# Order of DVE's work in the half slots of an expert layer: W1's low parts between the sums, W2's at the end

**Profile.** The page is one execution under the profiler, slowest core; times in us unless marked ns, Lnnn a source line. Parts: engine busy times, 40 slices in busy tenths (PEclk is TensorE's granted clock), DMA queues, the critical chain, the costliest instruction groups (busy, mean ns, idle before and its releaser), DMA issues.

```text
span 460.5 us, 9043 instructions
## 1 busy us (share of the span) xinstructions
PE 430.9 (94%) x3414; PEld 391.7 (85%) x3414; DVE 370.0 (80%) x524; ACT 313.0 (68%) x577; POOL 188.1 (41%) x123
## 2 busy tenths in 40 slices
PE   2889999989999799999999999999999999999995
PEld 1766656437899699999999999999999999999995
DVE  3843976594489799799989979998997999885997
ACT  6872404374944569678977968797786879686465
POOL 3010699790000315583654556365485622231000
PEclk9999999999999899999999999999999999999999
DMA  8354341021000777587767857776785876303805
GB/s 287 110 162 150 97 195 46 21 71 47 0 2 2 255 289 268 174 280 278 269 224 231 311 178 275 281 268 219 241 297 192 268 283 243 104 34 108 271 1 183
DMA packets 28225, 83.08 MB, mean 180 GB/s; under 512 B 3525, under 2 KB 18446, under 8 KB 21398
## 3 DMA queue, kind: packets, MB, share of 16 engines
q1 hardware_dynamic: 24006, 71.49, 45.3%
q0 software_dynamic: 3744, 10.23, 6.0%
q10 hardware_dynamic: 432, 0.79, 0.5%
HBM read 72.78 MB, written 9.31 MB: 178 GB/s over the span
## 4 chain that ended last, share of the span: by engine, by line
PE 62%; DVE 8%; issue 2%; ACT 1%; DVEq 0%
PE psum L1170 30%; PE psum L1155 24%; PE psum L1148 4%; PE psum L1150 2%; PE psum L1184 2%; DVE h_lo L1282 1%; DVE odd L1402 1%; DVE scratch L1265 0%; DVE w L1242 0%; ACT h_hi L1058 0%; DVE odd L1399 0%; DVE odd L1396 0%; DVE x_split L1257 0%; DVE w_lo L1247 0%; DVE hrow L1494 0%
## 5 line engine op out<-in xcount | busy, mean ns | idle before, releaser
L994 POOL DMA_INDIRECT xs<-rows_d,sources x39 | 67.1, 1722 | 81.7 <-PE psum L1184 41.5
L1001 POOL DMA_INDIRECT ys_d<-y,places x39 | 64.1, 1644 | 85.8 <-DVE y L1298 79.1
L1170 PE MATMUL psum<-w,h_hi 128*128 128x256 f32 x464 | 83.8, 284 | 3.3 <-DVE h_lo L1282 3.3
L1155 PE MATMUL psum<-x_split,w 128*128 128x256 f32 x576 | 71.4, 283 | 3.6 <-issue 2.3
L1282 DVE TENSOR_TENSOR h_lo<-scratch,h_hi 128x1024 fp32r<-128x1024 f32 (+1 forms) x64 | 68.3, 1072 | 8.0 <-ACT h_hi L1058 6.4
L1170 PEld LDWEIGHTS psum<-w,h_hi 128*128 128x128 f32 x464 | 71.5, 191 | 3.7 <-issue 3.7
L1155 PEld LDWEIGHTS psum<-x_split,w 128*128 128x128 f32 x576 | 69.2, 188 | 5.2 <-issue 3.0
L1170 PE MATMUL psum<-w,h_lo 128*128 128x256 f32 x232 | 65.3, 281 | 0.0
L1170 PE MATMUL psum<-w_hi,h_hi 128*128 128x256 f32 x208 | 59.8, 287 | 0.0
L1170 PE MATMUL psum<-w_hi,h_lo 128*128 128x256 f32 x208 | 58.8, 283 | 0.0
L1170 PE MATMUL psum<-w_lo,h_hi 128*128 128x256 f32 x208 | 58.8, 283 | 0.0
(11 more groups left out here) (216 smaller groups left out, 909.3 us busy)
## 6 DMA issues: line engine op xcount, KB each, us to landing
raw<-in_W_dram SPq DMA_DIRECT2D x28, 1024.0 KB, 5.1
odd<-in_W_dram SPq DMA_DIRECT2D x24, 1024.0 KB, 5.2
image<-in_x_dram SPq DMA_DIRECT2D x6, 768.0 KB, 7.4
rows_d<-hrow SPq DMA_DIRECT2D x4, 512.0 KB, 2.9
raw<-ys_d SPq DMA_DIRECT2D x8, 256.0 KB, 4.4
odd<-ys_d SPq DMA_DIRECT2D x8, 256.0 KB, 6.4
image<-in_x_dram SPq DMA_DIRECT2D x4, 384.0 KB, 6.6
b_rows<-in_b_dram SPq DMA_DIRECT2D x1, 1152.0 KB
```

The lines of the kernel that those rows point to most:

```text
L994: pool.indirect_dma_start(xs[:, u % 2, j, :], None, rows_d, bass.IndirectOffsetOnAxis(ap=sources[:, tile:tile + 1].bitcast(U32), axis=0)). ...
L1001: pool.indirect_dma_start(ys_d, bass.IndirectOffsetOnAxis(ap=places[:, tile:tile + 1].bitcast(U32), axis=0), y[:, u % 2, j, :], None).then ...
L1155: mm = pe.matmul(to, w[wpar][:, c, i], x_split[:, par, part, c, :], start=(n == 0 and c == 0), stop=(n == 2 and c == 1))
L1170: mm = pe.matmul(RB[:, 0:M] if last and j else G2[par][:, j * M:(j + 1) * M], h[:, par, ic, j * P:(j + 1) * P], w[wpar][:, ic, :], start=( ...
```

**Old kernel.**

| What | Value |
|---|---|
| time, median of three runs | 463.68 us |
| profiled execution: time, span | 462.3 us, 460.5 us |
| busy over the span: PE, DVE, ACT, POOL | 94%, 80%, 68%, 41% |
| busy from 163 to 407 us (the slots): PE, DVE, ACT | 240.66, 218.75, 191.72 us of 244.00 |
| granted TensorE clock in that stretch | 1.00 of full speed |
| PE's idle time before g1 of full slots and shared units (L1155), 160 to 408 us | 9.5 us |

**Reference program.**

```python
h = edge_filter(x)                                   # (8, 256, 256)
h = layernorm(h + state_space_conv(h))               # 2048 tokens of 256
logits = relu(h @ Wr1 + br1) @ Wr2 + br2             # 8 experts, top 2 of them per token
tg, ti = top_k(softmax(logits), 2); tg = softmax(tg / 2)
out = silu(h @ Ws1 + bs1) @ Ws2 + bs2                # shared expert
for e in range(8):
    he = silu(h @ We1[e] + be1[e]) @ We2[e] + be2[e] # 256 -> 1024 -> 256
    out = out + sum(tg * (ti == e)) * he
return layernorm(h + out)
```

**Change tried.** In half slots alone, DVE's w1l of the next weights stands between the two pairs of sums, where w2l stood; w2l of the slot's own weights is the slot's last. Full slots keep their order. ScalarE's and TensorE's programs are the same.

```diff
                 give(u - 2)
                 if half(u):
                     sums(u, (0, 1))
-                w2l(version(u))
-                if half(u):
+                    w1l(version(u) + 1)
                     sums(u, (2, 3))
-                h1h(u)
-                h1l(u, 0)
-                w1l(version(u) + 1)
-                xl(u + 1)
-                h1l(u, 1)
+                    h1h(u)
+                    h1l(u, 0)
+                    xl(u + 1)
+                    h1l(u, 1)
+                    w2l(version(u))
+                else:
+                    w2l(version(u))
+                    h1h(u)
+                    h1l(u, 0)
+                    w1l(version(u) + 1)
+                    xl(u + 1)
+                    h1l(u, 1)
```

**Outcome.** The kernel now needs 3.8% more time.

The changed kernel took 480.85 us (median, 480.0 to 481.62), the kernel before 463.94 us beside it: a ratio of 1.0376, 95% interval 1.0350 to 1.0402. It is slower by 16.9 us. The profiled execution took 481.03 us, its span is 479.2 us. The granted TensorE clock in the slots is 1.00 of full speed in this profile (163 to 425 us) as in the one before, so the clock does not explain the loss.

A forecast was written before the change was run, and what follows sets the result against it. The prediction took TensorE to set the pace in the expert slots, with almost no margin for late DVE inputs. Eight half slots at 2.2 us and the last at 0.9 made 18.5 us lost, so 482 us, range 475 to 487.

The forecast's parts named there:

- Where the kernel is bound: Expert slots: TensorE sets the pace, DVE's margin behind half slots is nearly nothing, and later full slots win nothing back.
- The wait: Half slots, ahead of W1's low part: DVE idles about 2.7 us until ScalarE has rounded W1.
- The first product behind a half slot: Start of the next slot: second sums, silus and x's rounding move back, so this product starts 0.9 us later.
- The second product: Two slots on: with W2's subtraction last, DVE ends at 257.9 instead of 255.62, so it starts about 2.2 us late.
- Eight at 2.2 us and one at 0.9 us: Loss over nine half slots: eight at 2.2 us, the last, with shared units behind it, at 0.9, making 18.5 us.
- a rival: First product after a half slot waits for W1's low part, ready 1.7 us sooner: about 461 us; faster 0.04, same 0.03.

**Why the prediction was right, and where its sizes were off.**

The main cause of the 16.9 us: W1's low part, put ahead of the second pair of sums, waits there for ScalarE's rounding of W1, and everything behind it on DVE waits too. In each of the nine half slots DVE stood idle for some 2.6 us (23.4 us in all, against none there before the change). With both pairs of sums put ahead of W1's low part, and W2's left last, the kernel took 460.95 us against 462.56 us for the kernel before in the same series of runs; with the changed order of DVE kept and ScalarE's rounding moved ahead of the first silus it took 465.49 us.

- **Where the kernel is bound.** The prediction said that TensorE sets the pace with a margin of tenths of a microsecond at two places behind each half slot, and that DVE's delays there are lost time. That held: the slots grew by 17.71 us, 17.3 of it at these two places, and the full slots between gave nothing back (4.05 us lost at slot 10, 4.11 at slot 11).
- **The wait.** It was put at about 2.7 us per half slot and measured 2.61. The reason is order: ScalarE rounds W1 behind the silus of the first sums, and the work that DVE could have done stands behind the wait in its program. In half slot 11 of the changed kernel the second sums, which need nothing of W1, began only at 249.87 us, behind W1's low part of 247.66 us. The Trainium skill says of these engines in "PSUM — Partial Sum Buffer", section "Engine vs sequencer instructions": "ScalarE/VectorE/GpSimdE queues are strict FIFO." The trace agrees: DVE ran the two in the order of its program.
- **The first product behind a half slot.** Forecast 0.9 us late, because the second sums, their silus and the rounding of the next x all move back; measured 0.78 to 0.82 us, nine times, 7.1 us in all. With W2's low part put between the sums too, so that the wait shrank to 0.43 us but the second sums still stood behind W1, this part alone stayed: the kernel took 469.19 us, 6.6 us above the one before.
- **The second product.** Forecast 2.2 us late with the first included, since the displaced W2 part takes time where DVE had no slack. Measured 1.99 to 2.17 us, 16.5 us for the eight. The idle time and the displaced subtraction cost this only together. Where DVE had no hole, with W2's low part still the slot's last (460.95 us), the second product lost 0.21 to 0.43 us, which the first product made up; where W2's low part filled the hole (469.19 us), the second product lost nothing further.
- **The terms that were mis-sized.** Eight at 2.2 us and one at 0.9 us made 18.5 us; they measured 2.06 us on average and 0.82 us, so 17.3 us. Nearly all of the difference is one step: the 2.2 us were worked out for slots 11 to 13 and taken as equal everywhere. On DVE they nearly were: behind all eight half slots x's low part for the second product was done 2.16 to 2.32 us later, beyond what had been lost ahead of that half slot. But before the change it was done only 0.11 us ahead of the product in slots 13 and 21, which lost 2.16 and 2.17 us, and 0.28 to 0.42 us ahead of it in the six others (8, 10, 16, 18, 24 and 26), which lost 1.99 to 2.06 us. (By its own numbers, 257.9 against 255.62 us, the forecast had DVE 2.28 us late there, rounded to 2.2; measured 2.16.) The predicted 482 us stood against 480.85 us. The sum also left out 0.4 us lost elsewhere in the slots and 0.54 us won behind them; that these nearly cancel is luck.
- **The way to no loss.** The prediction gave a small chance to a rival in which the first product behind a half slot waits for W1's low part, which does get ready sooner, and not for x's. The trace shows otherwise: in half slot 11 of the changed kernel W1's low part was done at 249.95 us, x's low part at 253.09 us, and the product started at 253.19 us.

The price of one such subtraction was read from the trace: 2.28 to 2.29 us for 2048 fp32 elements per partition. The Trainium skill's page "VectorE: DVE Perf Modes" (section "The TRN2 errata — SBUF-src ops pay a fixed extra latency per instruction") gives 2291 ns for an fp32 tensor_tensor add of that size. The trace agrees for the subtraction.

**What to carry to other kernels.**

An engine that works in program order should do first what is ready: before moving an operation up, look at when its input is made on the other engine, and at what would then queue behind the wait. Here one subtraction put ahead of ready work, and another put last in its stead, cost 16.9 us, because the input of the first was 2.6 us away and the work behind it fed that other engine. What a move to the end of a stage costs depends on the slack on the way there: without a hole, W2's low part put last cost the second product 0.21 to 0.43 us, and with the hole of 2.6 us the second product lost 1.21 to 1.39 us on top of the first's 0.8.

**What was not expected of the hardware.**

With W2's low part last in a half slot, its raw buffer comes free late and two loads of 1 MB are issued about 1.1 us apart (255.92 and 257.00 us, behind half slot 11 of the changed kernel). Over all such loads the median from issue to landing was 7.3 and 8.0 us, for the two kinds of raw buffer, instead of 5.1 and 5.2 us, and the traffic became uneven: in the changed kernel single slices of 12 us moved between 51 and 402 GB/s (168 to 419 us), against 104 to 311 GB/s before (161 to 403 us). In the kernel with both pairs of sums first and W2's low part last, at 460.95 us, the loads took 6.9 and 7.5 us in the median, and it was no slower for that: no wait in its slots is put down to these loads.

The kernel before also had a little left at the same place: doing both pairs of sums at once, with W2's low part last, shortened the slots by 2.27 us (238.97 against 241.24), as the waits of 0.23 to 0.74 us ahead of the first product behind each half slot closed.
